# GNN layer on one core: the first edge layer of the placed receivers, from one float32 product to two float32r products

**Profiler page.** How to read it: one execution, slowest core, us unless ns; L and a number is a source line. 1 busy time by engine, 2 the same in 40 slices (tenths; PEclk the granted TensorE clock), 3 DMA queues, 4 the chain that set the end, 5 groups by cost and what they waited for, 6 DMA issues and landing times.

```text
span 1045.8 us, 28546 instructions
## 1 busy us (share of the span) xinstructions
PE 945.0 (90%) x7066; PEld 755.5 (72%) x7066; DVE 825.2 (79%) x2883; ACT 529.1 (51%) x1029; POOL 705.7 (67%) x613
## 2 busy tenths in 40 slices
PE   1477999999999999999999999999999999999986
PEld 0265777777777777777777777777777777777764
DVE  8613888888878888888878888878888888878887
ACT  0013555555546555555546555546556555555543
POOL 7876777677757766776776776776677777766400
PEclk9787999999989999999999999999999999999999
DMA  3125667667657667667667667657667667657642
GB/s 67 26 64 132 147 152 177 164 148 180 160 128 184 156 149 184 157 156 175 164 147 171 159 155 174 164 144 175 160 150 178 164 151 177 165 138 178 150 107 77
DMA packets 306259, 155.70 MB, mean 149 GB/s; under 512 B 209033, under 2 KB 290437, under 8 KB 306233
## 3 DMA queue, kind: packets, MB, share of 16 engines
q1 hardware_dynamic: 175855, 84.19, 33.1%
q10 hardware_dynamic: 111306, 51.63, 17.3%
q0 software_dynamic: 19072, 19.57, 11.8%
HBM read 116.31 MB, written 38.95 MB: 148 GB/s over the span
## 4 chain that ended last, share of the span: by engine, by line
PE 85%; issue 6%; DVE 3%; DMA 2%; ACT 1%; SPq 1%; POOL 1%; ACTq 0%; DVEq 0%
PE ps_new L751 16%; PE ps_nh L743 16%; PE ps_node L784 8%; PE ps_node L737 8%; PE ps_msg L728 8%; PE ps_s L684 7%; PE ps_eh L712 5%; PE ps_eh L715 4%; PE ps_eh L701 4%; PE ps_eh L702 4%; PE ps_er L693 2%; PE ps_er L672 2%; PE ps_s L674 1%; PE ps_node L636 1%; DMA xwin<-in_x 1%
## 5 line engine op out<-in xcount | busy, mean ns | idle before, releaser
L568 POOL DMA_INDIRECT edge_recv<-in_x,gather_ids x204 | 212.4, 1041 | 148.0 <-PE ps_s L674 95.5
L572 POOL DMA_INDIRECT sender<-in_x,gather_ids x204 | 266.3, 1305 | 64.1 <-issue 57.1
L577 POOL DMA_INDIRECT edge_recv<-in_x,gather_ids x188 | 224.8, 1196 | 65.0 <-issue 64.7
L751 PEld LDWEIGHTS ps_new<-wn_sb,nhid 128*128 128x128 f32 x1568 | 200.8, 194 | 50.3 <-ACT nhid L945 27.8
L743 PE MATMUL ps_nh<-node_t,wn_sb 128*128 128x512 f32 x392 | 209.9, 619 | 0.0
L751 PE MATMUL ps_new<-wn_sb,nhid 128*128 128x64 f32 x1568 | 199.6, 272 | 1.6 <-ACT nhid L945 1.6
L939 ACT ACTIVATE node_t<-ps_node 128x512 f32<-128x512 f32 x196 | 117.1, 597 | 106.5 <-PE ps_node L784 106.4
L945 ACT ACTIVATE nhid<-ps_nh,bn_c 128x512 f32<-128x512 f32 x196 | 133.1, 682 | 69.8 <-PE ps_nh L743 69.8
L1216 DVE TENSOR_TENSOR y<-ps_new,xt 128x512 f32<-128x512 f32 x98 | 67.8, 692 | 104.5 <-PE ps_new L751 103.4
L728 PEld LDWEIGHTS ps_msg<-we_sb,ehid 128*128 128x128 f32 x784 | 103.3, 193 | 51.3 <-issue 44.5
L784 PE MATMUL ps_node<-onehot,windows_hi 128*64 128x128 f32 x784 | 132.0, 245 | 0.0
(11 more groups left out here) (105 smaller groups left out, 1375.1 us busy)
## 6 DMA issues: line engine op xcount, KB each, us to landing
windows<-messages SPq DMA_DIRECT2D x784, 33.0 KB
xt<-in_x SPq DMA_DIRECT2D x97, 256.0 KB
out<-res ACTq DMA_DIRECT2D x97, 256.0 KB
xwin<-in_x SPq DMA_DIRECT2D x188, 96.0 KB
edge_recv<-in_edge_attr ACTq DMA_DIRECT2D x97, 128.0 KB
messages<-rec ACTq DMA_DIRECT2D x94, 132.0 KB
rel_b<-rels SPq DMA_DIRECT2D x47, 256.0 KB
edge_recv<-in_x,gather_ids POOLq DMA_INDIRECT x392
```

The lines of the kernel that those rows point to most:

```text
L568: pool.indirect_dma_start(out=edge_recv[:, s, u, D:2 * D], out_offset=None, in_=x, in_offset=bass.IndirectOffsetOnAxis(ap=gather_ids[:, s, ...
L572: pool.indirect_dma_start(out=sender[:, s, u * D:(u + 1) * D], out_offset=None, in_=x, in_offset=bass.IndirectOffsetOnAxis(ap=gather_ids[: ...
L577: pool.indirect_dma_start(out=edge_recv[:, s, u, D:2 * D], out_offset=None, in_=x, in_offset=bass.IndirectOffsetOnAxis(ap=gather_ids[:, s, ...
L751: mm = pe.matmul(ps_new[:, (w * U + u) * D:(w * U + u + 1) * D], nhid[:, w, u * P:(u + 1) * P], wn2_sb[:, :], start=True, stop=True)
```

**Starting point.**

| what | value |
|---|---|
| median of 3 runs | 1045.33 us (1045.15 to 1047.2) |
| the profiled execution's own time | 1047.68 us |
| its span in the trace | 1045.8 us |
| PE busy | 945.0 us (90%) |
| PEld busy | 755.5 us (72%) |
| DVE busy | 825.2 us (79%) |
| POOL busy | 705.7 us (67%) |
| ACT busy | 529.1 us (51%) |
| chain of waits that ended last | PE 85%, issue 6%, DVE 3%, DMA 2% |
| mean granted TensorE clock | 0.973 of full speed |

**Task.**

```python
edge_in = jnp.concatenate([edges, nodes[receivers], nodes[senders]], axis=-1)
h = jax.nn.relu(edge_in @ We1 + be1)
new_edges = h @ We2 + be2
agg = jax.ops.segment_sum(new_edges, receivers, num_segments=nodes.shape[0])
node_in = jnp.concatenate([agg, nodes], axis=-1)
h2 = jax.nn.relu(node_in @ Wn1 + bn1)
new_nodes = h2 @ Wn2 + bn2
x = _layernorm(x + new_nodes, axis=-1)
```

**Modification.** The weights `we1_rr` are split once, before the loop, into a float32r part `we1_rr_hi` (by ScalarE) and the remainder `we1_rr_lo` (by VectorE). `recv_t` becomes a float32r tile. In `hide_picked` the float32 product with `we1_rr` is replaced by two float32r products, one for each part of the weights, with the same `recv_t`; the float32 product with `we1_es` is moved ahead of them. TensorE waits once for the split weights, before the first placed group.

```diff
-        recv_t = sb("recv_t", [P, U * P])
+        recv_t = sb("recv_t", [P, U * P], F32R)
+        we1_rr_hi = sb("we1_rr_hi", [P, H], F32R)
+        we1_rr_lo = sb("we1_rr_lo", [P, H], F32R)
...
                 pe.wait_ge(er_copied, g + 1)
                 pe.wait_ge(s_copied, g + 1)
                 pe.wait_ge(e_relu, g)
-                pe.matmul(ps_eh[:, :], we1_rr[:, :], recv_t[:, :], start=True, stop=False)
-                pe.matmul(ps_eh[:, :], we1_es[:, :], edge_recv_t[:, 1, :], start=False, stop=True)\
+                pe.matmul(ps_eh[:, :], we1_es[:, :], edge_recv_t[:, 1, :], start=True, stop=False)
+                pe.matmul(ps_eh[:, :], we1_rr_hi[:, :], recv_t[:, :], start=False, stop=False)
+                pe.matmul(ps_eh[:, :], we1_rr_lo[:, :], recv_t[:, :], start=False, stop=True)\
                   .then_inc(e_hidden, 1)
...
                         elif edges_too:
+                            if isinstance(i, int) and i == EARLY:
+                                pe.wait_ge(rr_low, 1)
                             pick_receivers(i)
                             turn_senders(i)
...
+                act.activation(we1_rr_hi[:, :], we1_rr[:, :], ACT.Copy).then_inc(rr_high, 1)
                 halve_receivers(EARLY)
...
+                dve.wait_ge(rr_high, 1)
+                dve.tensor_tensor(we1_rr_lo[:, :], we1_rr[:, :], we1_rr_hi[:, :], ALU.subtract).then_inc(rr_low, 1)
                 dve.wait_ge(placed, 2)
                 dve.wait_ge(spotted, 1)
```

More of the change, by code:

```diff
@@ L242, in gnn_resnorm @@
         pick_made = sem("pick_made")
+        rr_high = sem("rr_high")
+        rr_low = sem("rr_low")
         gathered = [sem(f"gathered{i}") for i in range(2)]
```

**After the run.** New time over old: 1.042, so slower.

| kernel | median | range | profiled execution's span | mean granted clock |
|---|---|---|---|---|
| before | 1046.26 us | 1045.15 to 1047.63 (4 runs) | 1045.8 us | 0.973 |
| after | 1091.66 us | 1089.8 to 1095.26 (4 runs) | 1089.7 us | 0.950 |

The ratio is 1.042 (95% interval 1.038 to 1.0461). The product itself became shorter, as the timeline of PE after shows (start us, us, engine, line, operation, tiles, count, [idle before]); it answers to the earlier trace rows.

A forecast was written before the change was run, and what follows sets the result against it. TensorE was taken to bound the odd half, where the change acts, and VectorE to close the loop in the even half. 1045.3 - 20.2 + 0.5 = 1025.6 us, between 1021 and 1033.

The forecast's parts named there:

- The size of the products: TensorE, odd half: two float32r products of 512 columns at 0.24 us each replace a 0.91 us product, about 0.43 us less.
- The rival on record: TensorE's new products: float32r time goes by columns, two cost 0.91 us, nothing saved, 1048.6 us; chance of slower 0.03.
- the slack: VectorE before new_nodes: its 1.04 us wait falls to about 0.6 us, taking the whole gain; TensorE's 0.78 us wait stays.
- the sum: Whole kernel: 47 iterations times 0.43 us give 20.2 us, less 0.5 us for splitting the weights once.

**Why the prediction was wrong.**

- The size of the products was right. Two float32r products of 512 columns were estimated at 0.48 us and a gain of 0.43 us; the stretch of both products went from 1.76 to 1.37 us, a gain of 0.39 us. The rival on record (float32r at 0.114 us for 128 columns, so nothing gained and 1048.6 us) was wrong: the kernel did become slower, but not for its reason.
- The step that failed was the slack. The prediction said that VectorE's wait of 1.04 us ahead of new_nodes could take in the whole gain, that its chain would then start and end earlier, and that TensorE's wait of 0.78 us before the placing matmuls would stay. The start did come 0.4 us earlier (11.08 us after the placing matmuls began, 11.49 before; the wait itself fell only to 0.91 us, not to 0.6). The end came later, and TensorE's wait grew to 1.61 us in the iteration followed. The prediction asked only whether VectorE itself was free. In the same chain VectorE reads the windows of messages, and these had next to no margin: before, it took them up at 517.49, 0.23 us after the last increment of their semaphore, and in a few iterations it waited 0.2 to 0.6 us for them already. Their loads hang on SyncE, whose chain of issues (x, placed rows, row numbers, windows) starts from VectorE's odd half, ahead of the stretch that became shorter: the first of them was issued 8.97 us after the placing matmuls began before, and 8.99 after. So the need came 0.39 us earlier and the loads did not.
- The main cause of the measured outcome is that the store of the odd group's messages, which ScalarE issues as TensorE's progress lets it, came out ahead of the last window load: 0.55 us before the end of the eight issues instead of 0.16. The windows then landed late, 2.70 us after the end of the last issue in the iteration followed instead of 1.72, and VectorE's waits for them rose from 8.7 to 46.4 us. Of the wait of about 1.5 us in such an iteration the later landing is the larger part, 1.2 us (15.80 us after the placing matmuls began instead of 14.64, medians), and the earlier need the smaller. With the store given to SyncE, behind the window loads, the same change ran in 1033.0 us instead of 1091.7; the old kernel with the same move of the store took 1037.8. With the store issued earlier in the old kernel, and nothing else changed, it took 1088.0 us beside 1040.5 (one run).
- How the store holds the windows up is read from the records, and was not tried by itself. In the iteration followed the windows' last packet ended at 518.06, but their semaphore's last increment came at 519.44, with the store's last at 519.60; before, the windows' last increment came 0.55 us after their last packet, now 1.38 us. The Trainium skill, page "DMA: Bandwidth & Descriptors", section "Queues, rings and completion order", says that the increment of a DMA's semaphore lands only after every earlier write of that DMA engine, across its queues. The trace agrees with that: the windows are on SyncE's queue, the store is on ScalarE's, and their last increments came 0.16 us apart, and in 23 of the 27 iterations with a wait for windows they came at most 0.2 us apart. It is not the only way: in the old kernel with the store issued 1.6 us before the end of the window issues, the windows' last packet itself ended 0.9 us later than before (14.97 us after the placing matmuls began, 14.08), and their last increment came 1.1 us behind the store's.
- The second part of the loss is TensorE's clock. TensorE's idle time before the placing matmuls grew from 0.79 us to as much as 2.1 us, and after 17 of the 27 iterations that waited for windows the granted clock fell to 1.2 GHz for a part of the next iteration (0.53 of full speed from 525.5 to 529.1). 17 of 45 iterations ran so, at 21.10 us instead of 19.38, which is 29 us; the 27 with the wait alone cost 26 us. In an iteration with a fallen clock TensorE is late enough that the windows are there in time, so the two kinds alternate for long stretches, and almost no iteration (one of 45, of 18.90 us) shows the gain.
- It was not the float32r products. The old kernel with its product left out, and none added, took 1086.9 us beside 1040.5 (one run), though it had 42 us less to do; the changed kernel with two more float32r products, as long as the old one, took 1041.1 us (ratio 1.0007, 0.9974 to 1.004). What counts is that TensorE came earlier.
- With the store given to SyncE in both kernels, the change gains 4.8 us between medians (1033.0 against 1037.8, ranges that overlap), not the 19.7 us of the sum (20.2 less 0.5). So the sum was also too large for a kernel without this store in the way. The part that was followed: placed rows of x land 0.64 us after ScalarE wants them in the iteration looked at, its copy of the next group's edges is late, and TensorE loses about 0.2 us of the 0.39 there; and in 3 of 45 iterations the clock fell, at about 1.9 us each, which it did in none of the old kernel with the same move.
- Open: waits for windows make an iteration about 1.4 us longer after the change (20.33 us, against 18.90 in the one iteration without them), but only 0.5 us with the store alone issued earlier in the old kernel (19.89 against 19.36). 0.39 us of the difference is the earlier need; the rest is that the windows' last increment came later (15.80 us after the placing matmuls began, against 15.31). Whether the output store has a part in this is not shown: the change moved it ahead of the first window load as well, by 0.1 us, and no run moved it alone.

**What to carry to other kernels.**

Before an engine is made faster, follow everything that the next engine in the loop takes in, not only whether it is idle: an input that is taken up without a wait may have no margin left, and the iterations that do wait for it, even 0.2 us, show it. A DMA whose issue follows the faster engine is moved against the loads that follow another one; where a store to HBM may come out ahead of loads that somebody waits for, issue it on their queue, behind them. Then count a new wait of TensorE twice, once as idle time and once for what its clock may do after it: here 27 iterations with the wait cost 26 us, and 17 with a fallen clock another 29 us.

**What the runs showed of the hardware.**

The second of two float32r products of 128x512 with 128 columns of weights takes TensorE 0.22 us from start to start (508.54 to 508.76), where the float32 product took 0.85 to 0.91 us; the pair takes 0.46 to 0.52 us (1.37 us less the float32 product beside it). That is about what eight float32r matmuls of 128 columns with 64 columns of weights take (0.06 us each, 0.48 us), so the larger weight loads did not show. A store to HBM had its last semaphore increment 1.0 to 1.5 us after its last packet (medians in five kernels). With the store issued 0.4 us earlier by the change, the semaphores of loads on another queue came 1.4 us after the end of their data instead of 0.55 us. Taking 42 us of work from the busiest engine, with nothing else changed, made a kernel 46 us slower.
